# Unread identity products in TensorE's gaps, and four key groups side by side in the first context chunk

**Profile.** The page is one execution under the profiler, slowest core; times in us unless marked ns, Lnnn a source line. Parts: engine busy times, 40 slices in busy tenths (PEclk is TensorE's granted clock), DMA queues, the critical chain, the costliest instruction groups (busy, mean ns, idle before and its releaser), DMA issues.

```text
span 639.7 us, 12391 instructions
## 1 busy us (share of the span) xinstructions
PE 602.2 (94%) x4340; PEld 476.6 (75%) x4340; DVE 369.5 (58%) x680; ACT 299.4 (47%) x424; POOL 228.6 (36%) x120
## 2 busy tenths in 40 slices
PE   5999999999999999999999999997697999979998
PEld 3877788888887677777776777764497988769996
DVE  3796621330434778878878777766564334366652
ACT  4435232233231555555555555564247667634441
POOL 2000200000001778888788888870001544400000
PEclk9999999999999999999999999999699899979999
DMA  8664545514529655566555666600130324144510
GB/s 305 228 227 161 173 170 180 191 72 157 203 93 282 165 149 146 147 164 159 153 143 143 158 165 156 156 29 2 26 145 28 132 76 188 67 181 151 196 66 33
DMA packets 29758, 92.17 MB, mean 144 GB/s; under 512 B 5473, under 2 KB 9569, under 8 KB 23009
## 3 DMA queue, kind: packets, MB, share of 16 engines
q1 hardware_dynamic: 28480, 89.67, 45.8%
q10 hardware_dynamic: 1248, 2.10, 0.9%
HBM read 65.02 MB, written 18.35 MB: 130 GB/s over the span
## 4 chain that ended last, share of the span: by engine, by line
PE 87%; DVE 4%; ACT 3%; issue 2%; POOL 1%; DMA 1%; SPq 0%; POOLq 0%; ACTq 0%; DVEq 0%
PE ps L333 17%; PE ps L334 16%; PE ps L335 16%; PE ps L1283 11%; PE ps L1368 9%; PE ps L1380 9%; PE ps L1394 4%; POOL p_sum L574 1%; PE ps L1354 1%; PE ps L1356 1%; DMA f_ring<-stream 1%; PE ps L1549 1%; PE ps L1562 1%; ACT probs L744 1%; PE ps L1265 1%
## 5 line engine op out<-in xcount | busy, mean ns | idle before, releaser
L693 ACT ACTIVATE p_ring<-ps 128x1024 f32<-128x1024 f32 x128 | 125.7, 1022 | 103.1 <-PE ps L1368 76.2
L957 DVE TENSOR_REDUCE m_part<-ps 128x1 f32<-128x512 f32 x240 | 150.5, 684 | 30.7 <-PE ps L1283 27.9
L574 POOL TENSOR_TENSOR p_sum<-p_sum,p_ring 128x1024 f32<-128x1024 f32 x60 | 142.9, 2381 | 9.4 <-ACT p_ring L693 5.3
L1283 PE MATMUL ps<-k_stack,q_max 96*128 96x512 f32 x240 | 87.3, 424 | 1.4 <-issue 0.6
L1368 PE MATMUL ps<-q_stack,k_stack 98*128 98x256 f32 x512 | 81.5, 288 | 0.2 <-ACT p_ring L693 0.2
L1368 PEld LDWEIGHTS ps<-q_stack,k_stack 98*128 98x128 f32 x512 | 75.8, 192 | 7.8 <-ACT p_ring L693 1.2
L1380 PE MATMUL ps<-p_ring,v_head 128*32 128x256 f32 x1024 | 71.6, 383 | 0.1
L333 PE MATMUL ps<-xt_h,h_ring 128*128 128x256 f32 x208 | 60.8, 292 | 2.1 <-DVE xt_l L1071 2.1
L910 DVE SCALAR_TENSOR_TENSOR kl_buf<-ps,biases,kh_buf 128x512 fp32r<-128x512 f32 x32 | 23.9, 749 | 64.0 <-ACT kh_buf L651 63.7
L333 PE MATMUL ps<-h_ring,wkv_h 128*128 128x512 f32 x128 | 52.4, 410 | 8.2 <-DVE l_ring L870 7.2
L334 PE MATMUL ps<-xt_l,h_ring 128*128 128x256 f32 x208 | 60.1, 289 | 0.0
(11 more groups left out here) (186 smaller groups left out, 1032.4 us busy)
## 6 DMA issues: line engine op xcount, KB each, us to landing
f_ring<-stream SPq DMA_DIRECT2D x29, 1024.0 KB, 4.9
k_stack<-kh_scratch SPq DMA_DIRECT2D x60, 256.0 KB, 4.6
kh_scratch<-kh_buf SPq DMA_DIRECT2D x32, 256.0 KB, 5.5
kl_scratch<-kl_buf SPq DMA_DIRECT2D x32, 256.0 KB, 5.8
v_head<-v_all SPq DMA_DIRECT2D x16, 512.0 KB, 3.0
k_stack<-kl_scratch SPq DMA_DIRECT2D x30, 256.0 KB, 4.2
v_all<-stream SPq DMA_DIRECT2D x4, 256.0 KB, 4.6
f_ring<-stream SPq DMA_DIRECT2D x4, 256.0 KB, 5.4
```

The costliest lines, as they stand in the source:

```text
L574: nc.gpsimd.tensor_tensor(p_sum[:, p, :], p_ring[:, 0, :] if n == 0 else p_sum[:, p, :], p_ring[:, c % 4, :], ALU.add).then_inc(sums_done, 1)
L693: nc.scalar.activation(p_ring[:, c % 4, :], ps[:, 2 * (c % 2):2 * (c % 2) + 2, :].rearrange("p b n -> p (b n)"), ACT.Exp, scale=XSCALE).th ...
L957: nc.vector.reduce_max(m_part[:, j // NT, j % NT:j % NT + 1], maximum_bank(j), AX.X).then_inc(max_read, 1)
L1283: nc.tensor.matmul(maximum_bank(j), q_max[p][0:SPLIT_ROWS, at128(j % NT)], k_stack[p][0:SPLIT_ROWS, j // NT * D:(j // NT + 1) * D], start= ...
```

**Starting point.**

| | before |
|---|---|
| time, median of 3 runs (lowest to highest) | 643.45 us (641.19 to 646.16) |
| the profiled execution's own time; its span | 641.48 us; 639.7 us |
| mean granted TensorE clock, share of full | 0.976 |
| PE (TensorE) busy | 602.2 us, 94% |
| DVE (VectorE) busy | 369.5 us, 58% |
| ACT (ScalarE) busy | 299.4 us, 47% |
| POOL (GpSimd) busy | 228.6 us, 36% |
| PE's share of the chain that ended last | 87% |

**Reference program.**

```python
def _L0_xattn_ref(x, cond, wq, bq, wkv, bkv, wp, bp):
    q = _qdq(x) @ _qdq(wq).T + bq
    kv = cond @ wkv.T + bkv
    k, v = jnp.split(kv, 2, axis=-1)
    ...
    attn = jax.nn.softmax(jnp.einsum('bnhd,bmhd->bhnm', q, k) * scale, axis=-1)
    o = jnp.einsum('bhnm,bmhd->bnhd', attn, v).reshape(B, N, C)
    return _qdq(o) @ _qdq(wp).T + bp

x = x + _L0_xattn_ref(_layernorm(x), ctx_2048, wq, bq, wkv, bkv, wp, bp)
x = x + _L0_attn_ref(_layernorm(x), weight_qkv, weight_proj)
x = x + _L0_ffn_ref(_layernorm(x), w_gate_up, w_down)
```

**Patch.** In the first chunk the order of the loops over key groups and slices is turned round: each slice `kt` is used for all four key groups, which accumulate in four PSUM banks (0 to 3) instead of two in turn, and the values of that chunk go to banks 4 and 5. ScalarE and VectorE split the value weights ahead of that chunk's keys instead of between its second and third group. The second chunk waits for the four value evacuations of the first before it transposes queries into those banks. Beside that, `keep_busy` issues float32 products of the 128x128 identity with itself into a bank that nobody reads: 10 at the very start, 2 ahead of the last merge, 10 and 2 ahead of the token transposes, 2 ahead of the projection, 16 (first norm) or 10 (second) ahead of the norm's transposes and 3 behind them.

```diff
+        def key_bank(c, g):
+            return bank(g if isinstance(c, int) and c == 0 else g % 2)
+        def value_bank(c, mt):
+            return bank((4 if isinstance(c, int) and c == 0 else 2) + mt % 2)
...
 (ScalarE, context_chunk)
+                if first:
+                    act.wait_ge(wv_loaded, 16)
+                    nc.scalar.copy(wkv_h[1][:], wkv_raw[:, 1]).then_inc(h_ready, 1)
                 for g in range(KT):
...
-                    if first and g == 1:
-                        act.wait_ge(wv_loaded, 16)
-                        nc.scalar.copy(wkv_h[1][:], wkv_raw[:, 1]).then_inc(h_ready, 1)
...
 (VectorE)
-            k_low(0, 0)
-            k_low(0, 1)
             dve.wait_ge(h_ready, CTX0 + 1)
             nc.vector.tensor_tensor(wkv_l[1][:], wkv_raw[:, 1], wkv_h[1][:].bitcast(F32),
                                     ALU.subtract).then_inc(l_ready, 1)
-            k_low(0, 2)
-            k_low(0, 3)
+            for g in range(KT):
+                k_low(0, g)
...
 (TensorE)
+            def keep_busy(count, to):
+                for _ in range(count):
+                    nc.tensor.matmul(bank(to)[:, 0:P], ident[:], ident[:], start=True, stop=True)
...
+                if first:
                     for kt in range(KT):
-                        if first and g == 0:
-                            wait_piece(pe, kt, piece_h, h_ready, 2)
-                            wait_piece(pe, kt, piece_l, l_ready, 2)
...
+                        wait_piece(pe, kt, piece_h, h_ready, 2)
+                        wait_piece(pe, kt, piece_l, l_ready, 2)
+                        for g in range(KT):
+                            last = key_block(g, kt)
+                            if kt == KT - 1:
+                                last.then_inc(k_done, 1)
...
                 if second:
+                    pe.wait_ge(v_evac, 4)
                     prepare_queries()
...
+            pe.wait_ge(consts_ready, 3)
+            keep_busy(10, 7)
             context_chunk(0, 0)
...
             pe.wait_ge(o_done, NT * (H - 1))
+            keep_busy(2, 3)
             merge(H - 1, last_two=True)
             for t in range(NT):
+                keep_busy(2 if t else 10, 3)
                 pe.wait_ge(quant_ready, NT + t + 1)
                 transpose_tokens(t, out_q).then_inc(tr_done, 1)
+            keep_busy(2, 3)
...
             def transpose_normalized(nth):
+                keep_busy(16 if nth == 1 else 10, 3)
                 for t in range(NT):
...
+                keep_busy(3, 3)
```

More of the change, by code:

```diff
@@ L650, in context_chunk @@
                     wait(act, k_stored[g], 32 * c)
-                    nc.scalar.activation(kh_buf[:, g, :], bank(g % 2), ACT.Identity,
+                    nc.scalar.activation(kh_buf[:, g, :], key_bank(c, g), ACT.Identity,
                                          bias=biases[:, KT + g:KT + g + 1]).then_inc(kh_evac, 1)
-                    if first and g == 1:
-                        act.wait_ge(wv_loaded, 16)
-                        nc.scalar.copy(wkv_h[1][:], wkv_raw[:, 1]).then_inc(h_ready, 1)
                 if first:
@@ L665, in context_chunk @@
                     nc.scalar.copy(v_all[:, :, 4 * c + mt, :],
-                                   bank(2 + mt % 2).rearrange("p (h d) -> p h d", d=DH)).then_inc(v_evac, 1)
+                                   value_bank(c, mt).rearrange("p (h d) -> p h d", d=DH)).then_inc(v_evac, 1)
                 if second:
@@ L909, in k_low @@
                 dve.wait_ge(kh_evac, 4 * c + g + 1)
-                nc.vector.scalar_tensor_tensor(out=kl_buf[:, g, :], in0=bank(g % 2),
+                nc.vector.scalar_tensor_tensor(out=kl_buf[:, g, :], in0=key_bank(c, g),
                                                scalar=biases[:, KT + g:KT + g + 1],
@@ L1291, in context_chunk, with key_block @@
                     split_chunk(c + CTX0)
-                for g in range(KT):
-                    wait(pe, kl_evac, 4 * c + g - 1)
+                def key_block(g, kt):
+                    return three_pass(key_bank(c, g), wkv_h[0][:, kt, at128(g)], wkv_l[0][:, kt, at128(g)],
+                                      h_ring[k][:, kt, :], l_ring[k][:, kt, :], kt == 0, kt == KT - 1)
+                if first:
                     for kt in range(KT):
-                        if first and g == 0:
-                            wait_piece(pe, kt, piece_h, h_ready, 2)
-                            wait_piece(pe, kt, piece_l, l_ready, 2)
-                        last = three_pass(bank(g % 2), wkv_h[0][:, kt, at128(g)], wkv_l[0][:, kt, at128(g)],
-                                          h_ring[k][:, kt, :], l_ring[k][:, kt, :], kt == 0, kt == KT - 1)
-                    last.then_inc(k_done, 1)
+                        wait_piece(pe, kt, piece_h, h_ready, 2)
[4 more added lines that the diff above has]
+                                last.then_inc(k_done, 1)
+                else:
+                    for g in range(KT):
+                        wait(pe, kl_evac, 4 * c + g - 1)
+                        for kt in range(KT):
+                            last = key_block(g, kt)
+                        last.then_inc(k_done, 1)
                 if first:
@@ L1309, in context_chunk @@
                     for kt in range(KT):
-                        last = three_pass(bank(2 + mt % 2), h_ring[k][:, kt, at128(mt)], l_ring[k][:, kt, at128(mt)],
+                        last = three_pass(value_bank(c, mt), h_ring[k][:, kt, at128(mt)], l_ring[k][:, kt, at128(mt)],
                                           wkv_h[1][:, kt, :], wkv_l[1][:, kt, :], kt == 0, kt == KT - 1)
```

**Effect.** The kernel now needs 1.3% less time.

The changed kernel takes 632.81 us (median of 4 runs, 630.14 to 635.79) beside 642.91 us for the kernel before (median of 4, 641.19 to 646.16). The medians lie 10.1 us apart. The ratio over the runs is 0.9866, 95% interval 0.9824 to 0.9908: 1.3% faster, or 8.6 us by the ratio (0.0134 x 642.91).

A forecast was written before the change was run, and what follows sets the result against it. The prediction took TensorE, busy for 94% of the span, to bound the kernel. Gains of 3.7 (start), 2.8 (first norm) and 1.3 us (second norm) summed to 7.8 us, giving 635.6 us, range 631.5 to 640.5.

The forecast's parts named there:

- forecast sum of 7.8 us: Whole kernel: gains of 3.7 us at the start, 2.8 at the first norm and 1.3 at the second.
- Start, forecast 3.7 us: First chunk's key products: early identity products and twelve products per piece end the block near 19 us, not 22.8.
- First norm (after cross-attention), forecast 2.8 us: Norm after cross-attention: fast level saves 0.9 us of projection, 0.5 of transposes and 1.4 of linear products behind.
- the 0.9 us that was counted: First norm: half of the projection leaves the chain at the fast level, 0.9 us; the rest hides behind VectorE.
- Second norm (ahead of the feed-forward part), forecast 1.3 us: Norm before feed-forward: 1.4 us of linear products and 0.5 of transposes, counted as 1.3; ten products cover half the gap.
- The rival, 645 us, that unread products delay needed work: Norms: if the clock falls anyway, 16 unread products take 6.9 us of a 4 us gap, spending the start's gain.

**Why the prediction was right, and which steps missed.**

The main cause of the measured 8.6 us (by the ratio; the medians are 632.81 against 642.91 us): TensorE runs at 2.4 GHz in three places where it had run at 1.2 GHz, because unread products fill its waits, and at the start each arriving piece gives twelve products instead of three. In the two profiled executions these places gave 3.83 us (start), 2.52 us (first norm and the linear products behind it) and 2.30 us (second norm and the same), 8.65 us together. The time was forecast at 635.6 us within 631.5 to 640.5, and the direction and mechanism were right; the sizes were off in both directions. That the forecast sum of 7.8 us comes so near is in part luck: its terms missed by -0.3 and +1.0 us, two stages that it held fixed moved by -4.5 and +1.5 us, and the median of the kernel before itself was 642.91, 640.89 and 641.14 us in three sets of runs.

- **Start, forecast 3.7 us.** Measured 3.85: the first value product starts at 18.95 instead of 22.80 us. The forecast took a fast clock and more ready work for each piece together, and that is how they work. The ten identity products took 0.46 us each (4.63 together) instead of the estimated 0.43, and still ended as the first piece was ready. With the first chunk's loops turned but no identity products at the start the block of key products ended at 20.52 us, since its first nine products ran 0.43 us apart; with the identity products but the old loop order it ended at 21.76 us, since the fast engine waited for the last piece until 12.60 us. The gain was still there when the query weights were transposed (43.34 against 47.17 us), as forecast. The Trainium skill says in "TensorE: Matmul & The Clock Gate", section "What's actually happening", that the slow clock is the state at rest and activity lifts it; the trace agrees, with a distance of 0.42 us between the first key products and 0.23 us after them, at 8.46 us with identities ahead and at 11.66 us without.
- **First norm (after cross-attention), forecast 2.8 us**: 1.4 for the projection and the transposes, 1.4 for the linear products behind them. Measured 2.52, with another split: 0.87 and 1.65 us. From the start of the projection to the transposes the time fell from 7.60 to 6.71 us, the 0.9 us that was counted. The two identity products ahead of the projection cost part of it: from the last token transposes to the projection it is now 0.73 us (441.93 to 442.66), before it was 0.39 (447.36 to 447.75). The transposes gave only 0.25 of the 0.5 us; TensorE, now fast, waited 0.33 and 0.60 us there for VectorE.
- **Second norm (ahead of the feed-forward part), forecast 1.3 us.** Measured 2.30. The forecast had 1.4 us for the linear products and 0.5 for the transposes, and took 0.6 off because ten products cover only half of the gap. That last step missed: the clock did not fall in the uncovered part. TensorE still waited 0.47 us there, and 0.34 and 0.60 us later, at a clock of 1.00. The two terms were mis-sized as well. The first 48 linear products gave 2.10 us, since the 1.4 was read from the stretch of 568 to 572 us alone, and the slow products began at 566.63. The transposes and all else ahead of them gave 0.20 instead of 0.5: only the second four of the eight transposes had been slow (1.07 against 0.66 us). Without the identity products behind the heads both norms with their linear products were 4.9 us longer together.
- **The rival, 645 us, that unread products delay needed work.** It needed the 16 products of the first norm to take 6.9 us. They took 3.73, because the clock held, and TensorE waited another 1.24 us behind them. The one delay of that kind in the trace is the 0.34 us ahead of the projection.
- **What the sum left out.** It treated the rest of the kernel as fixed. In the profiled execution the attention took 98.99 us against 94.49, and 4.5 us of the gain were gone; the heads took 1.5 us less than in the trace of before, where the clock stood at 0.57 from 206 to 210 us. Both are the clock again. With identity products in the attention's waits too the clock stayed at 1.00 in every slice, the attention took 92.80 us, and the time was 628.56 us with all four runs within 0.64 us. So the waits of 2.5 and 1.5 us in the attention are where the changed kernel's runs part, 630.1 to 635.8 us here and 631.3 to 639.7 when run again. The gain in the heads is not the change's: with the old start and identity products in the attention's waits alone, the clock did not fall in the heads either, and the rest of the context and the heads took 390.96 us, against 393.34 before and 391.81 with the change. The prediction's range held by its width there, not by its reasons.

What stays open: why the clock fell at all three of the attention's waits in some traces and at the first alone in others. It fell at three in both profiled executions of the changed kernel and in that of the kernel with its identity products but the old loop order (attention 97.42 us), and at one in the kernel before, with the part of the change at the start alone (94.58 us), and with the whole change but the identity products at the start (94.61 us). Runs with the norms' identity products but no filling of the attention's waits spread from 630.1 to 643.0 us. No run separates chance from an effect of what comes ahead of the attention.

**What to carry to other kernels.**

Look for stretches in which matmuls of one shape stand twice as far apart as elsewhere, see which wait lies ahead of them, and fill that wait with unread products into a bank that is free then, sized to end before the wait does. Where work arrives in pieces, order the loops so that each piece gives as much work as possible; a fast clock and ready work were worth more together (3.85 us) than their single gains added (3.32 us, from one trace of each). And when executions of one kernel differ by several microseconds, compare the granted clock stage by stage before any other explanation: filling the waits that were left took out the spread along with the loss.

**What the runs showed of the hardware that was not expected.**

- Waits of only 1.48 us were followed by 4 to 7 us of products at the slow spacing in the changed kernel's execution (granted clock 0.50 from 512 to 516 us), and in the execution of the kernel before waits of the same length were followed by 1.00. The section "HAM oscillation — how this bites in real kernels" of "TensorE: Matmul & The Clock Gate" in the Trainium skill describes the clock falling in waits inside a loop; here it fell behind waits of 1.48 us, shorter than the 3 to 5 us in its picture.
- One and the same attention took 92.80 us with no such fall, 94.5 us with one, and 97.4 to 99.0 us with three.
- A float32 identity product of 128 columns stands in the trace as two rows: 10 products are 20 rows, 4.63 us at the slow level and 2.48 us at the fast one.
- At the start PEclk shows full speed while the first key products stand 0.42 us apart, the slow spacing.
